# Patch tokens, LN1 and QKV of an early-fusion transformer: two stages written as one, by groups of images

## The chip, the cores and the metric

The kernel runs on one core of one Trainium2 chip. The metric is device time in microseconds (us) of one execution, lower is better; a kernel's time is the median of several executions.

## The reference, cut to what matters

```python
h = tok(x, W, b, cls_token)              # 16 images, 36 patches of 768 numbers each -> 256 channels, one cls row ahead
h = concatenate([h, txt], axis=1)        # + 77 text rows: (16, 114, 256)
h = h + attn0(layernorm(h), ...)         # 16 heads of 16; QKV, causal softmax, projection
h = h + moe(layernorm(h), ...)           # 8 experts, top 2
h = h + attn1(layernorm(h), ...)
h = h + ffn1(layernorm(h), ...)

# attn0, its first lines
x_proj = x @ Wqkv + bqkv
q = x_proj[:, :, :C].reshape(B, n_head, T, hd)
k = x_proj[:, :, C:2 * C].reshape(B, n_head, T, hd)
v = x_proj[:, :, 2 * C:].reshape(B, n_head, T, hd)
```

All arrays are float32. The change touches the first line up to q, k and v; the rest of the kernel is the same in both versions.

## The kernel before, in words

The state `H` (the tile h) stays in SBUF as 114 token rows on the partitions by 16 images by 256 channels. Rows 0 to 36 of an image are the cls row and its 36 patches, rows 37 to 113 its text. The images are taken in four groups of four (`G`, `GB`). The program is a chain of blocks; inside a block each engine has a queue written out by hand, and between two blocks all engines meet at a barrier.

**First block (lines 119 to 166), tokens.** SyncE loads, in this order: six pieces of the token weights `TW`, each followed by the piece of the first group's patches that meets it; the second group's patches; the first half of `h_base` (all 114 rows: patch bias and cls token in rows 0 to 36, text below); the patches of groups three and four; the second half of `h_base`; the identity. The patches stand transposed in SBUF, 128 of the 768 numbers of a patch on the partitions, and 128 columns for two images (64 each, of which 37 are used). TensorE holds such a piece of 128 columns as the weights and streams 256 columns of `TW` past it (line 148): 12 matmuls a group, which the profile counts as 24 passes, since a float32 matmul is two. The result is token rows on the partitions. VectorE adds them to the rows that were loaded into `H` (line 162), one image at a time, and gathers the statistics of LN1 (line 165).

**Second block (lines 210 to 308), LN1 and QKV.** SyncE loads the QKV weights and the mask after the barrier (line 217). VectorE turns the statistics of all 16 images into mean and variance (line 105), ScalarE takes one square root for all (line 113), VectorE the reciprocal (line 108), then the normalised rows (line 256). TensorE transposes them, 8 transposes a group (line 285); ScalarE moves the result to SBUF (line 240). When all four groups are there, TensorE makes K, V and Q for all 16 images: eight head pairs `n`, each of three chunks of 8 matmuls with 456 columns (line 293), of which four run side by side on 32 output partitions each. ScalarE moves each K/V chunk with its bias (line 244), VectorE each Q chunk (line 269) and then a copy with the two heads of the pair swapped (line 272). GpSimd adds the projection's bias to `H`, group by group (line 230).

The waits that order it:

```python
pe.wait_ge(xnT_ready, G * KT)                          # line 288: QKV after the last transpose
dve.wait_ge(h_loaded[g // 2], 32)                      # line 157: the loaded rows, before the first add
act.wait_ge(aggregated, 1)                             # line 112: one square root, after all 16 images
```

## Time and profile before

| | |
|---|---|
| median of 3 runs | 779.26 us (774.27 to 781.43) |
| the profiled execution | 782.41 us, its span 780.5 us |
| TensorE, matmuls, busy | 632.9 us, 81% of the span |
| VectorE busy | 386.4 us, 50% |
| ScalarE busy | 375.4 us, 48% |
| GpSimd busy | 215.1 us, 28% |

The profile is one execution. The span runs from the first to the last instruction. PE is TensorE's matmuls, PEld its weight loads (they overlap), DVE is VectorE, ACT ScalarE, POOL GpSimd, SPq SyncE's queue of loads. PEclk is the granted TensorE clock, 1.00 for 2.4 GHz and 0.50 for 1.2 GHz. In a row of the timeline the first number is the start and the second the duration, in us; in brackets stands how long the engine had been idle and who released it. L148 is line 148 of the kernel. In a table of groups the duration of one instruction is in ns.

### The profile page before, as it was taken

To read this page: it belongs to the slowest core of one execution; us is meant where nothing else is said; L and a number is where in the kernel's file an instruction comes from. 1 tells how busy PE (TensorE), PEld (TensorE's weight loads), DVE (VectorE), ACT (ScalarE), POOL (GpSimd) and SP (SyncE) were. 2 spreads that over 40 slices of the span, in tenths; PEclk is the share of its full clock that TensorE was granted. 3 is DMA by queue.
4 is the path that set the end of the run, shared out by engine and by line. 5 is a ranking of instruction groups with operands and counts; after the bars stand their busy time and mean duration, and the time that the engine had idled before them with its cause. 6 is when DMAs were issued, how large, how long until landed. Compare 5 with 4: busy or idle time off the path is not lost. (4 is left out here: it accounts for less than half of the span.)

```text
span 780.5 us, 15286 instructions
## 1 busy us (share of the span) xinstructions
PE 632.9 (81%) x4550; PEld 488.8 (63%) x4551; DVE 386.4 (50%) x1087; ACT 375.4 (48%) x904; POOL 215.1 (28%) x253
## 2 busy tenths in 40 slices
PE   6789788988857129999999999899188757987995
PEld 4644466666647018889998999799055445644553
DVE  0667677878552951111211111111442687589994
ACT  0045467556522415556655666465143635455452
POOL 0050000000000112333433433333230814056654
PEclk8989999999975558999999999999686588777555
DMA  7220000000024801452254323612400000000000
GB/s 237 67 83 1 2 2 2 2 1 3 2 92 147 279 7 32 119 179 40 35 150 118 69 34 103 194 34 34 110 1 0 0 1 1 0 12 18 24 18 25
DMA packets 25743, 44.44 MB, mean 57 GB/s; under 512 B 4937, under 2 KB 21025, under 8 KB 23426
## 3 DMA queue, kind: packets, MB, share of 16 engines
q1 hardware_dynamic: 19126, 34.72, 13.6%
q0 software_dynamic: 6576, 9.19, 6.9%
q8 instruction: 24, 0.39, 0.2%
q14 instruction: 17, 0.14, 0.1%
HBM read 33.51 MB, written 10.38 MB: 56 GB/s over the span
## 5 line engine op out<-in xcount | busy, mean ns | idle before, releaser
L974 PE MATMUL bank<-gathered_T,w 128*128 128x128 f32 x1056 | 128.5, 281 | 9.0 <-issue 8.2
L974 PEld LDWEIGHTS bank<-gathered_T,w 128*128 128x128 f32 x1056 | 126.4, 196 | 13.4 <-issue 10.4
L983 PE MATMUL bank<-w,hidden 128*128 128x256 f32 x528 | 124.9, 379 | 0.0
L922 ACT ACTIVATE hidden<-bank,b 128x128 f32<-128x128 f32 x264 | 95.0, 368 | 28.2 <-PE bank L974 12.2
L983 PEld LDWEIGHTS bank<-w,hidden 128*128 128x128 f32 x528 | 95.2, 190 | 10.2
L947 DVE TENSOR_TENSOR expert_out<-bank,b 128x256 f32<-128x256 f32 x33 | 14.0, 425 | 152.2 <-PE bank L983 130.6
L883 POOL DMA_INDIRECT h_rows<-weighted,scatter_tokens x34 | 54.3, 1598 | 36.8 <-DVE weighted L949 35.9
L922 ACT ACT_TABLE_LOAD x33 | 42.3, 1283 | 22.3 <-issue 19.9
L361 ACT ACTIVATE probs_T<-bank 114x456 f32<-114x456 f32 x64 | 34.8, 545 | 33.4 <-PE bank L491 33.4
L622 POOL MEMSET zero_rows<- 128x264 f32 x1 | 0.3, 318 | 170.0 <-POOLq L352 170.0
L409 DVE TENSOR_REDUCE row_max<-bank 114x4 f32<-114x456 f32 x64 | 40.0, 624 | 13.9 <-PE bank L475 13.9
L413 DVE TENSOR_TENSOR probs<-bank,row_max 114x456 f32<-114x456 f32 x64 | 40.5, 633 | 6.1
L877 POOL DMA_INDIRECT gathered<-x_rows,gather_tokens x35 | 35.3, 1007 | 28.4 <-POOL gather_tokens L894 27.5
L357 ACT ACTIVATE probs<-probs 114x456 f32<-114x456 f32 x64 | 37.2, 581 | 9.3 <-DVE probs L413 9.3
L913 ACT ACTIVATE gathered_T<-bank 128x256 f32<-128x256 f32 x34 | 13.1, 384 | 57.4 <-PE bank L962 57.4
L934 DVE COPY weights_next<-gathered 128x8 f32<-128x8 f32 x34 | 11.4, 335 | 57.1 <-DMA gathered<-x_rows,gather_tokens 37.8
L491 PE MATMUL bank<-identity,probs 114*114 114x114 f32 x256 | 35.1, 271 | 4.4 <-ACT y_normed_T L376 3.3
L1520 DVE MATCH_REPLACE8 score_rest<-top_exp,score_rest 114x256 f32<-114x256 f32 x96 | 38.5, 408 | 0.0
L1514 DVE MAX8 top_exp<-score_rest 114x8 f32<-114x256 f32 x96 | 35.7, 413 | 0.1
L148 PE MATMUL bank<-tok_w,patches_T 128*128 128x256 f32 x96 | 26.5, 444 | 7.7 <-DMA patches_T<-in_patches 7.7
L491 PEld LDWEIGHTS bank<-identity,probs 114*114 114x114 f32 x256 | 25.3, 136 | 9.9 <-ACT y_normed_T L376 4.0
L894 POOL CAST gather_tokens<-token_by_block 128x1 int32 (+1 forms) x34 | 6.3, 185 | 91.5 <-PE bank L962 91.5
(218 smaller groups left out, 1145.7 us busy)
## 6 DMA issues: line engine op xcount, KB each, us to landing
w<-in_w SPq DMA_DIRECT2D x16, 1024.0 KB, 7.2
patches_T<-in_patches SPq DMA_DIRECT2D x3, 768.0 KB, 12.2
x_rows<-moe_rows SPq DMA_DIRECT2D x1, 1848.0 KB
h<-in_h_base SPq DMA_DIRECT2D x2, 896.0 KB
h_rows<-h SPq DMA_DIRECT2D x1, 1792.0 KB
h<-h_rows SPq DMA_DIRECT2D x4, 448.0 KB
out<-out_tile SPq DMA_DIRECT2D x16, 112.0 KB
b<-in_b SPq DMA_DIRECT2D x8, 128.0 KB, 7.2
```

The source lines that it names most:

```text
L357: act.activation(PR[:, n % 2, b, :], PR[:, n % 2, b, :], ACT.Exp, scale=HD ** -0.5).then_inc(p_ready, 1)
L361: act.activation(PTR[:, n % 2, b, :], t_bank("p", n, b)[0:T, 0:GT], ACT.Copy).then_inc(t_moved, 1)
L409: dve.tensor_reduce(MX[:, b, :], s, AX.X, ALU.max).then_inc(max_made, 1)
L413: dve.tensor_tensor(PR[:, n % 2, b, :].rearrange("p (h s) -> p h s", h=HQ), s, MX[:, b, :].rearrange("p (h a) -> p h a", a=1).to_broadcast ...
L491: mm = pe.transpose(into[0:T, h * T:h * T + T], PR[:, n % 2, b, h * T:h * T + T], ID[0:T, 0:T])
L877: pool.indirect_dma_start(GX[:], None, x_rows, bass.IndirectOffsetOnAxis(ap=IG[:], axis=0)).then_inc(gathered, 16)
L883: pool.indirect_dma_start(h_rows, bass.IndirectOffsetOnAxis(ap=IS[:], axis=0), YW[:], None, compute_op=ALU.add).then_inc(scattered, 16)
L922: act.activation(HB[:, i, :], bank[i % 4][:, at:at + 128], ACT.Gelu, bias=B1[:, s, i:i + 1]).then_inc(hid_ready, 1)
L974: mm = pe.matmul(bank[i % 4][:, at:at + 128], W1[:, s, k, i * 128:i * 128 + 128], GXT[:, k, :], start=k == 0, stop=k == KT - 1)
L983: mm = pe.matmul(bank[5][:, 0:C], HB[:, i, :], W2[:, s, i, :], start=i == 0, stop=i == HT - 1)
L1514: dve.max(E8[:, s, r, :], REM[:, s, r, :]).then_inc(top, 1)
L1520: dve.match_replace(REM[:, s, r, :], E8[:, s, r, :], src[:, s, r, :], 0.0).then_inc(top, 1)
```

## The change

The two blocks become one, and the work in it goes by groups of images:

- Tokens the other way round: a 128 x 128 piece of `TW` is the weights, and the 148 used columns of a group (4 images of 37) stream past it. It is again 12 matmuls a group. The result has channels on the partitions; ScalarE copies it to SBUF (`move_patches`), TensorE transposes it back to rows (`tokens_to_rows`, 8 transposes a group).
- The rows 0 to 36 of `h_base` are loaded once, as `BASE` (37 x 256), and VectorE adds them to the tokens of two images at a time on the way to `H`; only text rows are loaded into `H`.
- LN1 goes by groups: statistics, mean and variance, square root, reciprocal, a shift of -mean/std. The normalised rows are made by ScalarE instead of VectorE (`normalise`).
- QKV of the first three head pairs is made in two halves, one for groups 0 and 1, one for groups 2 and 3, with 228 columns each (`PARTS`); the other five pairs stay whole.
- ScalarE's queue issues the loads of the first group's patches, SyncE's all others, the QKV weights too, without a barrier ahead of them.

The diff, cut to its core:

```diff
-mm = pe.matmul(bank[2 * (g % 2) + q][:, 0:C], PT[:, g, q, k, :], TW[:, k, :], start=k == 0, stop=k == PK - 1)
-dve.tensor_tensor(rows, bank[2 * (g % 2) + j // 2][at:at + NP + 1, 0:C], rows, ALU.add).then_inc(tok_added, 1)
-dve.tensor_scalar(XN2[:, g % 2, j, :], H[:, b, :], MV[:, b, 0:1], RS[:, b:b + 1], ALU.subtract, ALU.mult).then_inc(xn_ready, 1)
-pe.wait_ge(xnT_ready, G * KT)
...
+            PARTS = [(n, 0, 2) for n in range(3)] + [(n, 2, G) for n in range(3)] + [(n, 0, G) for n in range(3, NH // 2)]
...
+    def text_rows(i):
+        at = slice(i * 2 * GB, (i + 1) * 2 * GB)
+        for first, end in ((NP + 1, NP + 1 + 64), (NP + 1 + 64, T)):
+            sp.dma_start(H[first:end, at, :], h_base[first:end, at, :]).then_inc(h_loaded[i], 16)
+    for k in range(PK):
+        sp.dma_start(TW[:, k, :], tok_w[:, k, :]).then_inc(tok_w_loaded[k], 16)
+    sp.dma_start(ID[:], ident).then_inc(consts_loaded, 16)
+    sp.dma_start(BASE[:], h_base[0:NP + 1, 0, :]).then_inc(consts_loaded, 16)
+    sp.dma_start(PT[:, 1], patches[1]).then_inc(patches_loaded, 16)
+    text_rows(0)
+    for g in range(2, G):
+        sp.dma_start(PT[:, g], patches[g]).then_inc(more_patches_loaded[g - 2], 16)
+    text_rows(1)
+    for dst, src in ((WQ, wq), (BQ, bq)):
+        sp.dma_start(dst[:], src).then_inc(wq_loaded, 16)
+    for dst, src in ((WKV, wkv), (BKV, bkv)):
+        sp.dma_start(dst[:], src).then_inc(wkv_loaded, 16)
+    for dst, src in ((BP, bproj), (MF, mask4), (WP, wproj)):
+        sp.dma_start(dst[:], src).then_inc(late_loaded, 16)
...
+    def move_patches(g):
+        for o in range(KT):
+            act.wait_ge(tok_in_psum, g * KT + o + 1)
+            if g >= 2:
+                act.wait_ge(rows_in_psum, (g - 2) * 2 + 2)
+            act.activation(XP[:, g % 2, o, :], bank[2 * (g % 2) + o][:, 0:GB * (NP + 1)], ACT.Copy).then_inc(tok_moved, 1)
+    def root(g):
+        bs = slice(g * GB, g * GB + GB)
+        act.wait_ge(aggregated, g + 1)
+        act.activation(SD[:, bs], MV[:, bs, 1], ACT.Sqrt, bias=EP[0:T, :]).then_inc(std_made, 1)
+    def normalise(g):
+        act.wait_ge(shift_made, g + 1)
+        if g >= 2:
+            act.wait_ge(xnT_in_psum, (g - 1) * KT)
+        for j in range(GB):
+            b = g * GB + j
+            act.activation(XN2[:, g % 2, j, :], H[:, b, :], ACT.Identity, bias=NM[:, b:b + 1], scale=RS[:, b:b + 1]).then_inc(xn_ready, 1)
+    def move_xT(g):
         for k in range(KT):
             act.wait_ge(xnT_in_psum, g * KT + k + 1)
+            act.activation(XTA[:, k, :, g, :], bank[6 + k][:, 0:GT].rearrange("p (b t) -> p b t", t=T), ACT.Copy).then_inc(xnT_ready, 1)
+    def move_kv(i):
+        n, first, end = PARTS[i]
+        if i == 0:
+            act.wait_ge(wkv_loaded, 16 * 2)
+        for o in range(2):
+            c = 2 * n + o
+            act.wait_ge(kv_in_psum, 2 * i + o + 1)
+            act.activation(KVA[:].rearrange("p g (t c) -> p g t c", c=NH)[:, first:end, :, c],
+                           bank[o][:, 0:(end - first) * T].rearrange("p (g t) -> p g t", t=T),
+                           ACT.Identity, bias=BKV[:, c:c + 1]).then_inc(kv_made, 1)
+    for k in range(PK):
+        act.dma_start(PT[:, 0, :, k, :], patches[0][:, :, k, :]).then_inc(tok_w_loaded[k], 16)
+    move_patches(0)
+    move_patches(1)
+    root(0)
+    normalise(0)
+    root(1)
+    normalise(1)
+    move_xT(0)
+    move_patches(2)
+    move_xT(1)
+    move_patches(3)
+    root(2)
+    normalise(2)
+    move_kv(0)
+    move_xT(2)
+    root(3)
+    normalise(3)
+    move_kv(1)
+    move_xT(3)
+    for i in range(2, len(PARTS)):
+        move_kv(i)
...
+    def add_rows(g):
+        for q in range(2):
+            b = g * GB + 2 * q
+            rows = H[0:NP + 1, b:b + 2, :]
+            dve.wait_ge(rows_in_psum, g * 2 + q + 1)
+            dve.tensor_tensor(rows, bank[4 + q][0:NP + 1, :].rearrange("p (b c) -> p b c", c=C),
+                              BASE[:].rearrange("p (a c) -> p a c", a=1).to_broadcast([NP + 1, 2, C]), ALU.add).then_inc(tok_added, 1)
+    def norm_stats(g):
+        if g % 2 == 0:
+            dve.wait_ge(h_loaded[g // 2], 32)
+        for b in range(g * GB, g * GB + GB):
+            dve.wait_ge(tok_added, b // 2 + 1)
+            ins = dve.bn_stats(ST[:, b, :], H[:, b, :])
+        ins.then_inc(stats_made, 1)
+        dve.wait_ge(stats_made, 2 * g + 1)
+        for b in range(g * GB, g * GB + GB):
+            ins = dve.bn_aggr(MV[:, b, :], ST[:, b, :])
+        ins.then_inc(aggregated, 1)
+    def shift(g):
+        bs = slice(g * GB, g * GB + GB)
+        dve.wait_ge(std_made, g + 1)
+        dve.reciprocal(RS[:, bs], SD[:, bs]).then_inc(stats_made, 1)
+        dve.wait_ge(stats_made, 2 * g + 2)
+        dve.scalar_tensor_tensor(out=NM[:, bs], in0=MV[:, bs, 0], scalar=-1.0, in1=RS[:, bs],
+                                 op0=ALU.mult, op1=ALU.mult).then_inc(shift_made, 1)
+    dve.wait_ge(consts_loaded, 32)
     dve.tensor_copy(IB[:], ID[:])
+    add_rows(0)
+    norm_stats(0)
+    shift(0)
+    add_rows(1)
+    norm_stats(1)
+    shift(1)
+    add_rows(2)
+    add_rows(3)
+    norm_stats(2)
+    shift(2)
+    norm_stats(3)
+    shift(3)
...
+        def part(k, o):
+            moving = PT[:, g, :, k, :].rearrange("p q (j t) -> p q j t", j=2)[:, :, :, 0:NP + 1]
+            return pe.matmul(bank[2 * (g % 2) + o][:, 0:GB * (NP + 1)], TW[:, k, o * 128:o * 128 + 128], moving, start=k == 0, stop=k == PK - 1)
...
+    def tokens_to_rows(g):
+        pe.wait_ge(tok_moved, g * KT + KT)
+        for q in range(2):
+            if g:
+                pe.wait_ge(tok_added, (g - 1) * 2 + q + 1)
+            for j in range(2):
+                at = (2 * q + j) * (NP + 1)
+                for o in range(KT):
+                    mm = pe.transpose(bank[4 + q][0:NP + 1, j * C + o * 128:j * C + o * 128 + 128], XP[:, g % 2, o, at:at + NP + 1], ID[:, :])
+            mm.then_inc(rows_in_psum, 1)
+    def transpose_x(g):
         pe.wait_ge(xn_ready, g * GB + GB)
         for k in range(KT):
+            if g:
+                pe.wait_ge(xnT_ready, (g - 1) * KT + k + 1)
             for b in range(GB):
+                mm = pe.transpose(bank[6 + k][:, b * T:b * T + T], XN2[:, g % 2, b, k * 128:k * 128 + 128], ID[0:T, 0:T])
             mm.then_inc(xnT_in_psum, 1)
...
+    def part(i):
+        n, first, end = PARTS[i]
+        pe.wait_ge(xnT_ready, end * KT)
+        if i:
+            pe.wait_ge(kv_made, 2 * i - 1)
+        else:
+            pe.wait_ge(wkv_loaded, 16 * 2)
+            pe.wait_ge(tok_moved, G * KT)
+        chunk(bank[0], WKV[:, :, n * 64:n * 64 + 32], first, end, kv_in_psum)
+        if i >= 2:
+            pe.wait_ge(q_made, 2 * i - 3)
         else:
             pe.wait_ge(odd_w_made, 2)
+        chunk(bank[2 + i % 2], WQP[:, :, n, :], first, end, q_in_psum)
+        if i:
+            pe.wait_ge(kv_made, 2 * i)
+        chunk(bank[1], WKV[:, :, n * 64 + 32:n * 64 + 64], first, end, kv_in_psum)
+    patches_to_tokens(0)
+    pe.wait_ge(consts_loaded, 32)
+    patches_to_tokens(1)
+    tokens_to_rows(0)
+    tokens_to_rows(1)
+    patches_to_tokens(2)
+    transpose_x(0)
+    tokens_to_rows(2)
+    patches_to_tokens(3)
+    transpose_x(1)
+    tokens_to_rows(3)
+    part(0)
+    transpose_x(2)
+    part(1)
+    transpose_x(3)
+    for i in range(2, len(PARTS)):
+        part(i)```

What stands on two engines, before and after. First TensorE from the start of the program up to the first whole chunks of QKV. Before (patches_T are the weights, tok_w streams):

```order
L137 UNCONDITIONAL_BRANCH
L148 MATMUL bank<-tok_w,patches_T 128x256 x48
L124 UNCONDITIONAL_BRANCH
L276 UNCONDITIONAL_BRANCH
L285 MATMUL bank<-identity,attn_x 128x114 x32
L293 MATMUL bank<-attn_x_T,wkv 32x456 x8
L293 MATMUL bank<-attn_x_T,wq_pairs 32x456 x8
```

After, the same place (patch_rows_T is the tile `XP`, the tokens with channels on the partitions):

```order
L351 MATMUL bank<-patches_T,tok_w 128x148 x24
L374 MATMUL bank<-identity,patch_rows_T 37x128 x16
L351 MATMUL bank<-patches_T,tok_w 128x148 x12
L383 MATMUL bank<-identity,attn_x 128x114 x8
L374 MATMUL bank<-identity,patch_rows_T 37x128 x8
L351 MATMUL bank<-patches_T,tok_w 128x148 x12
L383 MATMUL bank<-identity,attn_x 128x114 x8
L374 MATMUL bank<-identity,patch_rows_T 37x128 x8
L389 MATMUL bank<-attn_x_T,wkv 32x228 x8
L389 MATMUL bank<-attn_x_T,wq_pairs 32x228 x8
L389 MATMUL bank<-attn_x_T,wkv 32x228 x8
L383 MATMUL bank<-identity,attn_x 128x114 x8
```

The tokens of groups three and four, the way back to rows and the transposes of LN1 now stand between each other, and half chunks of QKV stand ahead of the transposes of group three.

Then ScalarE, from the start to its first K/V chunks. Before:

```order
L113 ACT_TABLE_LOAD
L113 ACTIVATE ln_std<-ln_mean_var,eps 114x16
L240 ACTIVATE attn_x_T<-bank 128x4x114 x8
L244 ACTIVATE kv_T_all<-bank,bkv 128x456 x16
```

After, from its second square root on:

```order
L228 ACTIVATE ln_std<-ln_mean_var,eps 114x4
L236 ACTIVATE attn_x<-h,ln_shift,ln_rstd 114x256 x4
L241 ACTIVATE attn_x_T<-bank 128x4x114 x2
L223 ACTIVATE patch_rows_T<-bank 128x148 x2
L241 ACTIVATE attn_x_T<-bank 128x4x114 x2
L223 ACTIVATE patch_rows_T<-bank 128x148 x2
L228 ACTIVATE ln_std<-ln_mean_var,eps 114x4
L236 ACTIVATE attn_x<-h,ln_shift,ln_rstd 114x256 x4
L250 ACTIVATE kv_T_all<-bank,bkv 128x228 x2
L241 ACTIVATE attn_x_T<-bank 128x4x114 x2
L228 ACTIVATE ln_std<-ln_mean_var,eps 114x4
L236 ACTIVATE attn_x<-h,ln_shift,ln_rstd 114x256 x4
```

ScalarE had 8 copies ahead of its K/V chunks; now it has the normalised rows of all images and the token copies too, and the token copies of groups three and four stand behind the normalised rows and transposes of earlier groups.

## Rows read from the trace of the kernel before

**Rows 1.** Stretches of time: start:end, length, busy time by engine, clock, DMA.

```profile
core 0: us, PE busy (x) PEld busy (x) DVE busy (x) ACT busy (x) POOL busy (x), PEclk, DMA share, GB/s
...
14.00:15.40 1.40, 0.00 (x0) 0.00 (x0) 0.00 (x0) 0.00 (x0) 0.00 (x0) 0.72 1.00 268
15.40:20.50 5.10, 5.09 (x12) 4.11 (x13) 1.06 (x3) 0.00 (x0) 0.00 (x0) 0.50 1.02 328
...
24.00:34.20 10.20, 10.18 (x48) 8.61 (x46) 5.85 (x16) 0.00 (x0) 0.00 (x0) 1.00 0.03 11
...
41.20:45.00 3.80, 3.74 (x19) 3.46 (x20) 3.02 (x10) 2.09 (x4) 0.00 (x0) 0.50 0.62 217
45.00:46.00 1.00, 0.88 (x7) 0.66 (x5) 0.95 (x3) 0.60 (x3) 0.00 (x0) 0.84 0.10 37
...
47.80:84.30 36.50, 36.50 (x384) 14.92 (x384) 24.11 (x22) 16.68 (x15) 9.00 (x4) 1.00 0.01 1
```

**Rows 2.** Timeline of QKV: its first pieces, its end, the next stage.

```profile
47.79 1.74 PE L293 MATMUL bank<-attn_x_T,wkv 128*32 128x456 f32 x16 [0.78 <-ACT attn_x_T L240]
49.32 1.74 PE L293 MATMUL bank<-attn_x_T,wq_pairs 128*32 128x456 f32 x16
49.65 1.08 ACT L244 ACTIVATE kv_T_all<-bank,bkv 128x456 f32<-128x456 f32 x1 [2.01 <-PE bank L293]
...
84.32 2.18 DVE L272 STREAM_SHUFFLE q_T_all<-q_T_all 128x456 f32<-128x456 f32 x1
87.03 0.95 PE L471 MATMUL bank<-mask,identity_bf 114*114 114x456 bf16 x4 [2.31 <-PEq L213]
87.91 1.07 PE L475 MATMUL bank<-kv_T_all,q_T_all 16*114 16x114 f32 x32
```

**Rows 3.** Timeline of the loads and the tokens.

```profile
0.75 0.41 SPq L128 DMA_DIRECT2D tok_w<-in_tok_w  x1
...
8.09 0.60 SPq L131 DMA_DIRECT2D patches_T<-in_patches  x1
...
15.41 18.77 PE L148 MATMUL bank<-tok_w,patches_T 128*128 128x256 f32 x72 [3.44 <-DMA patches_T<-in_patches]
...
29.11 1.78 DVE L162 TENSOR_TENSOR h<-bank,h 37x256 f32<-37x256 f32 x4 [2.16 <-PE bank L148]
34.22 1.78 DVE L162 TENSOR_TENSOR h<-bank,h 37x256 f32<-37x256 f32 x4 [2.02 <-PE bank L148]
35.92 1.39 DVE L165 BATCH_NORM_STATS2 ln_stats<-h 114x6 f32<-114x256 f32 x4
37.84 1.17 DVE L105 BATCH_NORM_AGGREGATE ln_mean_var<-ln_stats 114x2 f32<-114x6 f32 x16 [0.53 <-PEq L124]
39.10 0.31 ACT L113 ACTIVATE ln_std<-ln_mean_var,eps 114x16 f32<-114x16 f32 x1
39.73 2.67 DVE L256 TENSOR_SCALAR attn_x<-h,ln_mean_var,ln_rstd 114x256 f32<-114x256 f32 x8
41.26 5.75 PE L285 MATMUL bank<-identity,attn_x 114*128 114x114 f32 x32 [7.08 <-DVE attn_x L256]
```

**Rows 4.** Timeline of TensorE in the expert stage, 2.4 GHz.

```profile
303.22 3.73 PE L974 MATMUL bank<-gathered_T,w 128*128 128x128 f32 x32
306.79 1.89 PE L983 MATMUL bank<-w,hidden 128*128 128x256 f32 x8
308.52 0.38 PE L962 MATMUL bank<-identity,gathered 128*128 128x128 f32 x2
```

**Rows 5.** Groups by line: count, busy us, mean ns, idle before.

```profile
L413 DVE TENSOR_TENSOR probs<-bank,row_max 114x456 f32<-114x456 f32 x64 | 40.5, 633 | 6.1
L365 ACT ACTIVATE v_rows<-bank 114x256 f32<-114x256 f32 x16 | 6.1, 380 | 3.7 <-PE bank L484 3.7
L240 ACT ACTIVATE attn_x_T<-bank 128x456 f32<-128x456 f32 x8 | 4.2, 551 | 4.0 <-PE bank L285 3.9
L1442 ACT ACTIVATE score_top<-score_top,score_sum_recip 114x256 f32<-114x256 f32 x32 | 14.5, 500 | 28.2 <-POOL score_top L1402 28.2
```

More of the change, by code:

```diff
@@ L215, in _ @@
                     def _(sp):
-                        for dst, src in ((WKV, wkv), (WQ, wq), (BKV, bkv), (BQ, bq), (WP, wproj), (BP, bproj), (MF, mask4)):
-                            sp.dma_start(dst[:], src).then_inc(attn_w_loaded, 16)
+                        def text_rows(i):
[17 more added lines that the diff above has]
+                            sp.dma_start(dst[:], src).then_inc(late_loaded, 16)
                     @block.gpsimd
@@ L235, in _ @@
                     def _(act):
-                        on_scalar(act)
-                        for g in range(G):
+                        def move_patches(g):
[4 more added lines that the diff above has]
+                                act.activation(XP[:, g % 2, o, :], bank[2 * (g % 2) + o][:, 0:GB * (NP + 1)], ACT.Copy).then_inc(tok_moved, 1)
@@ L238, in _ @@
+                        def move_xT(g):
                             for k in range(KT):
                                 act.wait_ge(xnT_in_psum, g * KT + k + 1)
-                                act.activation(XTA[:, k, :, g, :], bank[4 + 2 * (g % 2) + k][:, 0:GT].rearrange("p (b t) -> p b t", t=T), ACT.Copy).then_inc(xnT_ready, 1)
-                        act.wait_ge(attn_w_loaded, 16 * n_loads)
-                        for c in range(NH):
-                            act.wait_ge(kv_in_psum, c + 1)
-                            act.activation(KVA[:].rearrange("p g (t c) -> p g t c", c=NH)[:, :, :, c], bank[c % 2][:, 0:GT].rearrange("p (g t) -> p g t", t=T),
-                                           ACT.Identity, bias=BKV[:, c:c + 1]).then_inc(kv_made, 1)
@@ L265, in _ @@
                         dve.wait_ge(odd_b_made, 2)
-                        for n in range(NH // 2):
-                            dve.wait_ge(q_in_psum, n + 1)
-                            qa = QA[:].rearrange("p g (t c) -> p g t c", c=NH)
-                            dve.tensor_scalar(qa[:, :, :, 2 * n], bank[2 + n % 2][:, 0:GT].rearrange("p (g t) -> p g t", t=T),
+                        qa = QA[:].rearrange("p g (t c) -> p g t c", c=NH)
+                        for i, (n, first, end) in enumerate(PARTS):
+                            dve.wait_ge(q_in_psum, i + 1)
+                            dve.tensor_scalar(qa[:, first:end, :, 2 * n], bank[2 + i % 2][:, 0:(end - first) * T].rearrange("p (g t) -> p g t", t=T),
@@ L270, in _ @@
                                               BQP[:, n:n + 1], None, ALU.add).then_inc(q_made, 1)
-                            dve.wait_ge(q_made, 2 * n + 1)
-                            dve.stream_shuffle(qa[:, :, :, 2 * n + 1], qa[:, :, :, 2 * n], swap).then_inc(q_made, 1)
-                        dve.wait_ge(q_made, NH)
-                        dve.wait_ge(mask_made, 1)
+                            dve.wait_ge(q_made, 2 * i + 1)
+                            dve.stream_shuffle(qa[:, first:end, :, 2 * n + 1], qa[:, first:end, :, 2 * n], swap).then_inc(q_made, 1)
@@ new lines, in tokens_to_rows @@
+                        def tokens_to_rows(g):
[5 more added lines that the diff above has]
+                                    at = (2 * q + j) * (NP + 1)
+                                    for o in range(KT):
+                                        mm = pe.transpose(bank[4 + q][0:NP + 1, j * C + o * 128:j * C + o * 128 + 128], XP[:, g % 2, o, at:at + NP + 1], ID[:, :])
+                                mm.then_inc(rows_in_psum, 1)
@@ L286, in _, with chunk @@
                                 mm.then_inc(xnT_in_psum, 1)
-                        pe.wait_ge(attn_w_loaded, 16 * n_loads)
-                        pe.wait_ge(xnT_ready, G * KT)
-                        def chunk(into, w, in_psum):
+                        def chunk(into, w, first, end, in_psum):
                             for k in range(KT):
                                 for j in range(GB):
-                                    mm = pe.matmul(into[32 * j:32 * j + 32, 0:GT], w[:, k], XTA[:, k, j].rearrange("p g t -> p (g t)"),
+                                    mm = pe.matmul(into[32 * j:32 * j + 32, 0:(end - first) * T], w[:, k], XTA[:, k, j, first:end, :].rearrange("p g t -> p (g t)"),
@@ L311, in early_fusion, with psb @@
+                        transpose_x(1)
[5 more added lines that the diff above has]
+                        for i in range(2, len(PARTS)):
+                            part(i)
+            def psb(name, shape, dt=F32):
+                return p2.enter_context(nc.sbuf_tensor(name, shape, dt))
             PR = psb("probs", [T, 2, GB, GT])
```

118 lines of the change are left out of this document (42 added, 76 removed).

## Prediction

> **What bounds the kernel now.** I read four views of the stage, in this order.
>
> The table of stretches [rows 1] shows where TensorE works without a gap: from 47.8 to 84.3 us it is busy 36.50 of 36.50 us at a clock of 1.00. That is QKV, 24 chunks of 1.53 us (47.79 to 49.32 [rows 2]). Nothing in the change makes QKV shorter; the number of columns stays. So the change can pay only by letting QKV run unbroken from an earlier moment.
>
> The end of QKV [rows 2] is VectorE's last swap, 84.32 + 2.18 = 86.50 us, and the next stage's first matmul at 87.03. Both versions end on the same kind of chunk, so this tail stays as it is.
>
> The timeline of the head [rows 3] shows what lies ahead of 47.8: the second group's patches are issued at 8.09 and let TensorE go at 15.41, 7.3 us later; three groups of tokens pass until 34.2; then TensorE stands idle for 7.08 us while VectorE finishes statistics, mean and variance, and normalised rows behind a barrier; then 5.75 us of transposes. ScalarE does nearly nothing there, 2.09 us of the 3.80 between 41.2 and 45.0 [rows 1].
>
> The clock column [rows 1] is the fourth thing. After 3.44 us without work before 15.41 [rows 3] it is 0.50, in which 12 passes of 256 columns took 5.1 us, 0.425 us each; at 2.4 GHz eight take 306.79 to 308.52, 0.216 each [rows 4]. So the low level doubles a pass. After the 7.08 us of idling the level is 0.50 again, and 0.84 in the microsecond from 45.0: it rose about 45.3, 4 us after the work began.
>
> **The change part by part.** The new block is a chain through all engines up to the last transposes of LN1 (group four); behind them TensorE has the rest of QKV in one piece. I add up the chain at 2.4 GHz, from the landing of the second group's patches, then ask what the clock takes.
>
> *Landing.* SyncE issued one load every 0.61 us (12 from 0.75 to 8.09 [rows 3]). The second group's patches are now its ninth load, behind six weight pieces, the identity and the constant rows, since ScalarE issues the first group's: about 5.7. With the 7.3 us that this load took before, it lands at 13.0. Bounds: the 2.46 MB up to its end at 328 GB/s [rows 1] from 0.75 on give 8.3; the old landing is 15.4. I take 13.0, the same load's own time.
>
> A rule of the Trainium skill stands against this part: "DMA: Bandwidth & Descriptors", in its section on why a DMA increments its semaphore by 16, says that a load runs on the largest number of engines up to 16 that divides its slowest dimension; 37 rows have none but 1. By it the constant rows would put 37 KB on one engine of sixteen, by a sixteenth of the measured rate 1.9 us ahead of the second group's patches there, and the sum below would end 1.9 us later. No load of the kernel before has such a shape, so no row speaks to it.
>
> *Tokens.* A pass has 148 columns instead of 256. Passes of 128 columns with a 128 x 128 weight load each go every 0.112 us (32 from 303.22 to 306.79), those of 256 every 0.216 [rows 4], so one of 148 takes about 0.128. 24 are 3.07 us, against 5.11 (34.22 - 29.11 [rows 3]). The weights aren't kept from pass to pass: every pass has another 128 x 128 piece, and only columns are saved. Of the 2.04 us a group saves, the 8 new transposes back take 8 x 0.112 = 0.90.
>
> *VectorE.* An add of 37 x 512: 456 columns take 0.633 [rows 5], so 0.71, and two make a group, 1.42 against 1.78. Statistics stay at 1.39 a group, mean and variance are a quarter of 1.17, 0.35 with its latency.
>
> *ScalarE.* Copy of 148 columns: 0.380 for 256 and 0.551 for 456 [rows 5] give 0.29, taken as 0.30. A normalised row, scale and bias from a tile, is in no row: VectorE's took 2.67/8 = 0.33 [rows 3], and ScalarE's scaling by a tile 0.50 for the same 256 columns [rows 5]. I take 0.45, near ScalarE's own row; 1.80 a group. A root is at most 0.31 [rows 3]; root, reciprocal, shift and their handovers are taken as 0.80. From TensorE to a reader it is 0.33 us (49.32 to 49.65 [rows 2]), elsewhere about 0.1.
>
> The chain, each step behind the last, in us after the landing:
> 1. Tokens of group two 3.07; first half of group one's way back 0.45 + 0.33; adds 1.42, statistics 1.39, mean and variance 0.35; the small steps 0.80: 7.8.
> 2. VectorE does group two while ScalarE normalises group one: 1.42 + 1.39 + 0.35 + 0.80; normalise group two 1.80: 13.6.
> 3. Only now ScalarE reaches the transposes of group one and the tokens of group three: 2 x 0.55 + 2 x 0.30 + 0.1: 15.4. TensorE, whose next instruction is that way back to rows, waits about 5 us.
> 4. Way back 0.90, tokens of group four 3.07, transposes of group two 0.80 and a handover 0.1: 20.2; ScalarE's four copies again, partly beside them: 22.0.
> 5. Way back of group four, first half, 0.88 with handovers; adds 1.42; VectorE has the adds of group four ahead of the statistics of group three: 1.74; small steps 0.80, normalise 1.80: 28.6. In this time TensorE has only the first half part of QKV, 2.3 us.
> 6. ScalarE: two half copies of K/V (half of 1.08 to 1.16, taken as 0.6) and two of transposes, 2.3; small steps 0.80; normalise 1.80: 33.5. Last transposes and handover 0.9: 34.4.
>
> So the last transposes end at 13.0 + 34.4 = 47.4. Two of the six half parts of QKV lie before, 2 x 2.28 us; of 36.5 us 31.9 are left, to 79.3; with the tail of 2.2 us the stage ends at 81.5 instead of 86.5: 5.0 us won, all at 2.4 GHz. Beside these remaining parts ScalarE (1.2 of 2.28 a half) and VectorE (3.3 / 2 of 2.28) have room, and GpSimd's bias too; the first table load of ScalarE hides behind the loads. The 0.55 MB of constant rows that are no longer loaded and the earlier QKV weights cost and give nothing: 6.9 MB in all at 328 GB/s are in by 22 us, before the half parts start.
>
> *The clock.* TensorE's own pieces on the chain are 3.07 + 0.45 + 4.77 + 0.45 + 0.80 = 9.5 us, and low they cost as much again. Low throughout, with a QKV that starts low and loses up to 2.8 us (5.6 us at half speed, as from 15.4 on), would be 12.3. No cost at all would need a clock that outlives the gaps. I take 3.8: the tokens of group two start after a gap like that before 15.41 (+2.2), step 4 after 5 us of idling (+1.6). Net -5.0 + 3.8 = -1.2 us. The profiled execution has 782.4 (a span of 780.5 and 1.9 around it), so 781.2; the median of the runs stands 3.1 below that execution, which makes 778.1.
>
> The Trainium skill, "TensorE: Matmul & The Clock Gate", Part 4, holds that transposes don't count as activity for the clock. By it the head with its 64 transposes would lean to the low level. Here the trace disagrees: from 41.2 to 45.3 TensorE ran nothing but transposes [rows 1, 3], and the clock rose.
>
> **The rivals.**
> - *A real gain.* The clock stays high through the gaps (-5.0) and the landing comes nearer the bytes, 10.6 (-2.4): -7.4, 771.9. With normalised rows at VectorE's 0.33 the three groups on the chain give 12 x 0.12 = 1.4 more: 770.5. For it: SyncE is relieved of six loads. Against it: the gap of step 3 is longer than the one that lowered the clock before 15.41.
> - *Slower: the head never leaves 1.2 GHz.* Bursts of 1 to 5 us with gaps of 2 to 5, the place is steps 1 to 6 and the first half parts, the price 12.3 - 5.0 = +7.3: 786.6; with the landing at 15.4, 789.0. It decides from about 5 us of doubled TensorE work on. For it: 0.50 in both starts of the kernel before. Against it: each time the level rose within 4 to 6 us of work.
> - *Slower: narrow chunks don't halve.* If a half chunk of 228 columns took the 1.53 us of a whole one, the 18 half chunks cost 18 x 0.765 = 13.8 us more, 791.9. Against it: passes of 114 columns, four at a time, went every 0.03 us (32 in 1.07 [rows 2]), and halves need one every 0.048.
>
> **How the numbers follow.** The forecast, level within a few us, gets 0.61; the real gain 0.20; the low head 0.15; the narrow chunks 0.04. About 1% (7.8 us) is what a measurement can tell from no change. Faster by more needs the gain's further half: 0.10. Slower by more is the low head with the late landing, 0.04, and the narrow chunks, 0.04: 0.08. Within 1%: 0.82. The range runs from the gain at 771 to the low head short of its full price, 786.
>
> **What would show it.** Right: TensorE lets the second group's tokens go about 13, idles some 5 us before the way back of group three, and QKV runs unbroken from 50 to 52 with the stage's end near 85. Wrong: landing by 10 or past 15; 1.00 in the clock column from 13 on; ScalarE's normalised rows away from 0.45; more than 0.8 us for a half chunk; a gap in TensorE behind the last transposes.

## The result, and the profile after

| | before | changed |
|---|---|---|
| median of 20 runs each, side by side | 781.46 us | 783.11 us |
| ratio, with its 95% interval | | 1.0052, 1.0029 to 1.0076 |
| forecast, as a change of the time | | -1.2 us |
| the profiled execution | 782.41 us | 782.85 us, its span 781.0 |

The changed kernel is slower by a few tenths of a per cent, where a small gain was forecast. It stayed within 1% and inside the range; the sign was wrong. The ratio is taken over the fast runs alone, without one execution of 1219.57 us of the kernel before, and so is not the quotient of the medians.

The stretches of the stage in the changed kernel, to be held against [rows 1] (start:end, length, busy time by engine, granted clock, DMA):

```profile
11.28:14.87 3.59, 0.00 (x0) 0.03 (x1) 0.00 (x0) 0.29 (x1) 0.00 (x0) 1.00 1.00 197
14.87:19.80 4.93, 4.93 (x26) 4.92 (x27) 0.00 (x0) 0.29 (x1) 0.00 (x0) 0.65 1.04 315
19.80:32.80 13.00, 7.77 (x57) 6.75 (x55) 7.16 (x25) 7.55 (x16) 1.90 (x4) 0.84 0.66 163
32.80:41.00 8.20, 7.14 (x61) 6.47 (x64) 1.92 (x4) 1.36 (x4) 4.06 (x2) 0.83 0.00 0
41.00:51.80 10.80, 7.66 (x100) 4.78 (x92) 7.12 (x30) 7.67 (x17) 3.27 (x2) 0.84 0.01 3
51.80:86.07 34.27, 32.43 (x433) 14.14 (x432) 24.77 (x28) 17.74 (x21) 1.51 (x1) 1.00 0.01 1
```

From 51.8 on TensorE is without a gap up to VectorE's last steps. From 14.87 to 51.80 it works 27.5 of 36.9 us (4.93 + 7.77 + 7.14 + 7.66), and the clock is below 1.00 in each of these four stretches. TensorE's timeline has the steps:

```profile
14.87 4.93 PE L351 MATMUL bank<-patches_T,tok_w 128*128 128x148 f32 x24 [3.60 <-DMA patches_T<-in_patches]
22.08 3.20 PE L351 MATMUL bank<-patches_T,tok_w 128*128 128x148 f32 x24
26.19 1.00 PE L383 MATMUL bank<-identity,attn_x 114*128 114x114 f32 x8 [0.91 <-ACT attn_x L236]
31.08 1.93 PE L374 MATMUL bank<-identity,patch_rows_T 128*37 128x128 f32 x8 [3.89 <-ACT patch_rows_T L223]
32.80 4.52 PE L351 MATMUL bank<-patches_T,tok_w 128*128 128x148 f32 x24
45.74 1.78 PE L383 MATMUL bank<-identity,attn_x 114*128 114x114 f32 x8 [3.06 <-ACT attn_x L236]
50.88 1.00 PE L383 MATMUL bank<-identity,attn_x 114*128 114x114 f32 x8
51.81 0.98 PE L389 MATMUL bank<-attn_x_T,wkv 128*32 128x228 f32 x16
```

The same 24 passes take 3.20 us (group three, at 22.08) and 4.93 or 4.52 us (groups two and four, each behind a gap): the low clock, seen directly. The gap of 3.89 us at 31.08 is the wait of step 3. Its cause stands on ScalarE, where the copies of group three's tokens, in PSUM since 25.3, come behind the second group's normalised rows and the first group's turned rows:

```profile
27.73 2.07 ACT L236 ACTIVATE attn_x<-h,ln_shift,ln_rstd 114x256 f32<-114x256 f32 x4 [0.45 <-DVE ln_shift L305]
29.71 0.96 ACT L241 ACTIVATE attn_x_T<-bank 128x456 f32<-128x456 f32 x2
30.57 0.46 ACT L223 ACTIVATE patch_rows_T<-bank 128x148 f32<-128x148 f32 x2
```

The end of the stage, beside [rows 2]: the last swap begins at 83.88 instead of 84.32.

```profile
83.88 2.19 DVE L337 STREAM_SHUFFLE q_T_all<-q_T_all 128x456 f32<-128x456 f32 x1
90.11 0.63 DVE L530 TENSOR_REDUCE row_max<-bank 114x4 f32<-114x456 f32 x1 [4.04 <-PE bank L596]
```

So in these two profiles the stage ends 0.43 us earlier, and still the kernel is slower. The experiments ask why.

### The profile page after: what moved, and what is told of

The parts are those of the page before. It is cut to its first block and busy times, and to the rows that moved or that the text cites. A ratio compares the mean times of both kernels' runs of the same rounds, so it can differ in the third digit from the quotient of the medians.

```text
span 781.0 us, 15672 instructions
## 1 busy us (share of the span) xinstructions
PE 632.4 (81%) x4726; PEld 493.4 (63%) x4727; DVE 381.3 (49%) x1078; ACT 388.3 (50%) x938; POOL 215.4 (28%) x254
## 5 line engine op out<-in xcount | busy, mean ns | idle before, releaser
L530 DVE TENSOR_REDUCE row_max<-bank 114x4 f32<-114x456 f32 x64 | 39.9, 624 | 17.0 <-PE bank L596 17.0
L534 DVE TENSOR_TENSOR probs<-bank,row_max 114x456 f32<-114x456 f32 x64 | 40.5, 633 | 6.1
L1563 ACT ACTIVATE score_top<-score_top,score_sum_recip 114x256 f32<-114x256 f32 x32 | 14.5, 500 | 27.9 <-POOL score_top L1523 27.9
```

Of the source, the lines that this page charges most:

```text
L530: dve.tensor_reduce(MX[:, b, :], s, AX.X, ALU.max).then_inc(max_made, 1)
L534: dve.tensor_tensor(PR[:, n % 2, b, :].rearrange("p (h s) -> p h s", h=HQ), s, MX[:, b, :].rearrange("p (h a) -> p h a", a=1).to_broadcast ...
```

## The experiments

"Last chunk" below is the start of VectorE's last swap of QKV; 2.2 us later the stage ends.

**1. Both kernels again, and with the seam filled.** First theories: A, the clock falls more often in the gap between QKV and attention; B, the head ends later in most executions; C, the difference is chance. Two kernels unchanged, two with three dummy matmuls behind the last QKV chunk, into a bank that nothing reads:

```diff
+for _ in range(3):
+    pe.matmul(bank[5][:, 0:400], WKV[:, 0, 0:128], XTA[:, 0, 0].rearrange("p g t -> p (g t)")[:, 0:400], start=True, stop=True)
```

b_again: 

> The kernel before, unchanged, for a second profile and more times. Theory A (the clock falls in the gap between QKV and attention, and does so in more executions of the changed kernel): attention starts at a clock of 1.00 here, the first row_max of attention near 89 us, the time within 0.3% of the other runs of before. Theory B (the head of the changed kernel ends later in most executions than in the profiled one): the stage of before ends again at 86.5 us, give or take 0.5. Theory C (the two profiles differ by chance, and so do the stages behind): this second profile differs from the first by 3 us or more somewhere between 87 and 230 us.

a_again: 

> The changed kernel, unchanged, for a second profile. Theory A: QKV's last swap ends near 86 us as in the first profile, the clock column between 86 and 105 us shows 0.5 to 0.7 again, the end of attention comes 1 to 4 us later than in before. Theory B: QKV's last swap ends at 88 to 91 us, since the clock falls at other places of the head. Theory C: the stage ends near 86 and attention starts at 1.00, so the dip of the first profile was chance.

b_seam: 

> Before with three matmuls of 400 columns more (2.0 us at 2.4 GHz, into a bank that nobody reads) behind the last chunk of QKV, so that TensorE's gap ahead of attention is 0.5 us instead of 2.7. Theory A: attention always starts high; before loses little there, so its time falls by 0 to 1.5 us. Theory B: no difference, within 0.5 us. Theory C: falls by as much as a_seam does, 1 to 3 us.

a_seam: 

> The changed kernel with the same three matmuls behind its last chunk of QKV. Theory A: the time falls by 3 to 5 us below the changed kernel's, to before's or under it, and the clock between 86 and 105 us is 1.00. Theory B: the time stays 4 us above before's. Theory C: falls by 1 to 3 us, as b_seam does.

Measured against the kernel before: b_again 1.0015 (0.9984 to 1.0046), a_again 1.0005 (0.9971 to 1.0039), b_seam 0.9993 (0.9964 to 1.0023), a_seam 1.0024 (0.9993 to 1.0055). None of the four differs by more than its interval. But the profile of b_again, the same kernel as in [rows 2, 3], shows another head:

```profile
13.66 16.01 PE L148 MATMUL bank<-tok_w,patches_T 128*128 128x256 f32 x72 [1.94 <-DMA patches_T<-in_patches]
36.75 6.31 PE L285 MATMUL bank<-identity,attn_x 114*128 114x114 f32 x32 [7.08 <-DVE attn_x L256]
80.32 2.19 DVE L272 STREAM_SHUFFLE q_T_all<-q_T_all 128x456 f32<-128x456 f32 x1
```

The 72 passes begin 1.75 us earlier, take 16.01 us in place of 18.77, and the last chunk comes at 80.32, 4.0 us before that of the profile I predicted from.

As they were put down, all three theories missed. A wanted a_seam 3 to 5 us below the changed kernel; its ratio, 1.0024, lies between the changed kernel's own (1.0005 and 1.0052), although attention's first four matmuls now ran high (0.95 us, against 1.65 in the changed kernel's first profile). And the clock falls there in before too: from 80 to 110 us it is 0.77 in b_again, as in both profiles of the changed kernel, and with the seam filled both kernels still have a low stretch (0.89 from 80 to 112 us). B wanted before's stage to end near 86.5 again and the changed kernel's at 88 to 91; they ended at 82.5 and 84.3. C wanted two profiles of before to differ by 3 us or more behind 87 us; they differ by 4.0 us, but in the head. What is left is the core of B, that the heads differ from execution to execution and the changed kernel's may end later on average.

**2. Both heads at one clock.** Dummy matmuls where TensorE idles in the head, into banks that nothing reads; what is computed for the output stays.

In b_warm the first line stands behind groups one and four of the tokens, the second ahead of LN1's transposes:

```diff
+for _ in range(6): pe.matmul(bank[6][:, 0:C], PT[:, 0, 0, 0, :], TW[:, 0, :], start=True, stop=True)
+for _ in range(12): pe.matmul(bank[0][:, 0:128], ID[:], ID[:], start=True, stop=True)
```

In a_warm `keep_clock` issues matmuls of 148 columns:

```diff
 patches_to_tokens(0)
+keep_clock(bank[7], 8)
...
 transpose_x(0)
+keep_clock(bank[2], 10)
...
 part(0)
+pe.wait_ge(tok_added, G * 2)
+keep_clock(bank[5], 8)
```

b_warm: 

> The kernel before, with dummy matmuls of 256 columns put on TensorE where it idles in the head: 6 behind the first and the fourth group of the tokens, 12 of 128 columns ahead of LN1's transposes, all into banks that nothing reads then. They compute nothing that is used. Theory 'the two heads are alike at one clock': the clock stays up from about 13 us on, the second group's 72 passes take 16.0 us as they did in one of the earlier profiles, and the last QKV chunk begins at 80 to 81 us (it has been at 80.3, 82.9 and 84.3 in the three profiles of this kernel); the time is about 1 us lower, 0.998 to 1.000 of the kernel before. Rival 'before has a shorter head at any clock': the last chunk begins before 79 us. Rival 'the clock of the head does not matter behind it': the head ends earlier but the time is the same within 0.2%.

a_warm: 

> The changed kernel, with dummy matmuls of 148 columns in the three gaps of TensorE in the head: 8 behind the first group's passes, 10 behind the first turn of rows for QKV, 8 behind the first QKV part, all into banks that nothing reads then. They compute nothing that is used. Theory 'the two heads are alike at one clock': the last QKV chunk begins at 81 to 82.5 us (it has been at 83.9, 82.1 and 83.7), so within 1.5 us of where it begins in the kernel before with its own fill, and the time is 0.999 to 1.003 of the kernel before. Theory 'ScalarE's queue bounds the chain': little of it is gained at all, since the third group's way back waits for ScalarE's copies and not for TensorE; the last chunk begins at 82.5 to 84, with the normalised rows of group three still begun near 43 us. Rival 'the clock is all of it': the last chunk begins before 80.

Measured: b_warm 780.60 us, ratio 1.0007 (0.9974 to 1.0041); a_warm 777.48 us, ratio 0.9937 (0.9907 to 0.9967). The granted clock is 1.00 in both heads from 12 to 80 us. b_warm:

```profile
14.53 15.70 PE L148 MATMUL bank<-tok_w,patches_T 128*128 128x256 f32 x72
79.41 2.19 DVE L275 STREAM_SHUFFLE q_T_all<-q_T_all 128x456 f32<-128x456 f32 x1
```

and a_warm:

```profile
14.39 3.27 PE L351 MATMUL bank<-patches_T,tok_w 128*128 128x148 f32 x24 [0.99 <-DMA patches_T<-in_patches]
28.92 1.07 PE L378 MATMUL bank<-identity,patch_rows_T 128*37 128x128 f32 x8 [1.33 <-ACT patch_rows_T L223]
46.98 0.98 PE L393 MATMUL bank<-attn_x_T,wkv 128*32 128x228 f32 x16
78.99 2.19 DVE L337 STREAM_SHUFFLE q_T_all<-q_T_all 128x456 f32<-128x456 f32 x1
```

At one clock the two heads are alike: from the second group's first pass to the last chunk 64.88 us before, 64.60 changed. My second theory, that ScalarE's queue leaves the fill nothing to gain, was wrong in that: the last chunk came 4.3 us earlier than in the changed kernel's mean (83.30, table below), as the rival "the clock is all of it" had it. For b_warm the last chunk came a little before the 80 to 81 of "alike at one clock", and the rival "the clock of the head does not matter behind it" has its sign: the head ends 2.5 us before the mean of the kernel before (81.9, table below), and the time is the same. Hence experiment 5. In b_warm the second group's passes start right behind the fill, without a wait, so the fill may have held them up; the chain is counted from their start.

**3. ScalarE's order.** In the changed kernel only ScalarE's queue is altered; a_order_warm has the dummy matmuls too.

```diff
 normalise(0)
+move_patches(2)
 root(1)
 normalise(1)
 move_xT(0)
-move_patches(2)
-move_xT(1)
 move_patches(3)
+move_xT(1)
```

a_order: 

> The changed kernel with one thing altered on ScalarE: its copies of the third group's patches stand ahead of the second group's root and normalised rows, and those of the fourth group ahead of the second group's turned rows. Theory 'ScalarE's queue bounds the chain': the third group's way back begins near 27 us in place of 31.1, its normalised rows near 38 in place of 43.6, the last QKV chunk begins 4 to 6 us earlier than in the changed kernel (77 to 79 us), and the time is 0.992 to 0.997 of the kernel before, faster than both. Rival 'VectorE bounds it': the statistics of groups three and four stand behind the adds, the normalised rows move by under 2 us and the time is that of the changed kernel, 1.000 to 1.005. Rival 'the clock takes it back': the head ends 4 us earlier and the time moves by under 1 us, since the next stage starts at 1.2 GHz for longer.

a_order_warm: 

> Both alterations of the changed kernel together: ScalarE's copies of groups three and four earlier, and the dummy matmuls in TensorE's gaps. Theory 'ScalarE's queue bounds the chain, and the clock adds to it': the last QKV chunk begins at 75.5 to 78 us, 1 to 2 us earlier than with the order alone, and the time is 0.990 to 0.996 of the kernel before. If the order alone does nothing, this does what the dummy matmuls alone do.

Measured: a_order 774.32 us, ratio 0.9902 (0.9865 to 0.9938); a_order_warm 774.45 us, 0.9917 (0.9889 to 0.9945). Both are faster than both kernels. In a_order (VectorE's statistics of group three, ScalarE's normalised rows, the last chunk):

```profile
27.04 1.04 PE L374 MATMUL bank<-identity,patch_rows_T 128*37 128x128 f32 x8
32.38 1.28 DVE L285 TENSOR_TENSOR h<-bank,patch_bias 37x512 f32<-37x512 f32 x2 [3.42 <-PE bank L374]
33.59 1.39 DVE L293 BATCH_NORM_STATS2 ln_stats<-h 114x6 f32<-114x256 f32 x4
36.17 2.07 ACT L236 ACTIVATE attn_x<-h,ln_shift,ln_rstd 114x256 f32<-114x256 f32 x4 [0.44 <-DVE ln_shift L305]
76.30 2.18 DVE L337 STREAM_SHUFFLE q_T_all<-q_T_all 128x456 f32<-128x456 f32 x1
```

The way back of group three starts at 27.04, without a wait, where it stood at 31.08. The last chunk comes 7.0 us before the changed kernel's mean. So the order of one in-order queue held the chain, and the wait of step 3 was no property of the work.

With the clock held at 1.00 as well (a_order_warm) the last chunk comes at 76.11, only 0.2 earlier and not 1 to 2, and no more time is gained. Here the fill itself stands in the way. ScalarE has copied group three by 24.23, but TensorE has ten dummy matmuls, 20 passes, ahead of the way back:

```profile
23.78 0.45 ACT L223 ACTIVATE patch_rows_T<-bank 128x148 f32<-128x148 f32 x2
24.76 2.71 PE L368 MATMUL bank<-patches_T,tok_w 128*128 128x148 f32 x20
27.31 1.03 PE L378 MATMUL bank<-identity,patch_rows_T 128*37 128x128 f32 x8
```

In a_order the low clock makes the second group's passes take 6.00 us, where they take 3.27 with the fill. The fill wins these 2.7 us and gives them back ahead of the way back, which starts at 27.31 against 27.04. What the order would give at one clock without that delay is not shown.

**4. One part undone, one load moved, one more queue.** a_whole makes all QKV chunks whole, behind the last transposes; a_base issues the constant rows behind the second group's patches; a_order_dve adds to a_order the third group's statistics ahead of the fourth group's adds.

```diff
-PARTS = [(n, 0, 2) for n in range(3)] + [(n, 2, G) for n in range(3)] + [(n, 0, G) for n in range(3, NH // 2)]
+PARTS = [(n, 0, G) for n in range(NH // 2)]
```

In a_base TensorE's wait for the constants moves behind `patches_to_tokens(1)` as well:

```diff
-sp.dma_start(BASE[:], h_base[0:NP + 1, 0, :]).then_inc(consts_loaded, 16)
 sp.dma_start(PT[:, 1], patches[1]).then_inc(patches_loaded, 16)
+sp.dma_start(BASE[:], h_base[0:NP + 1, 0, :]).then_inc(consts_loaded, 16)
```

a_order_dve, on top of a_order:

```diff
 add_rows(2)
-add_rows(3)
 norm_stats(2)
 shift(2)
+add_rows(3)
 norm_stats(3)
```

a_whole: 

> The changed kernel with one part undone: the first three QKV chunks are whole again (456 columns), so all of QKV stands behind the last transposes, on TensorE and in ScalarE's queue. Theory 'the half chunks earn what they move into the gaps': 6 half chunks of three 0.95 us pieces, 2.4 us for each of two parts, stood ahead of the last transposes, and the last QKV chunk begins 3 to 5 us later than in the changed kernel (86 to 88 us in place of 82.1 to 83.9); the time is 1.005 to 1.010 of the kernel before, and so 3 to 5 us over the changed kernel. Rival 'the chunks only fill gaps that end with ScalarE': without the kv copies in ScalarE's queue the last transposes come 2 us earlier, the last chunk begins 2 us later or less, and the time is 1.002 to 1.005.

a_base: 

> The changed kernel with one load moved: the 37 constant rows of 37 KB are issued behind the second group's patches and not ahead of them, and TensorE waits for the constants behind the second group's passes. Theory 'the 37 rows hold up the landing' (the rival of the term Landing): the second group's passes begin 1 to 2 us earlier, at 12 to 13 us in place of the 12.8 to 14.9 of the profiles so far (12.83, 13.67, 13.83, 14.87). Theory 'the landing is set by the bytes ahead of it and varies by itself': it stays within 12.8 to 14.9. By either the time is that of the changed kernel within 2 us (1.000 to 1.005 of the kernel before), since the first rows of h are then later by as much as the constant rows land later.

a_order_dve: 

> The changed kernel with ScalarE's copies earlier, as before, and on VectorE the third group's statistics and shift ahead of the fourth group's adds. In the profile with ScalarE's order alone the third group's adds end at 28.96 us and its statistics begin at 33.59, behind the fourth group's adds. Theory 'the next thing that holds the chain is VectorE's queue': the third group's normalised rows begin near 33.5 us (36.17 with ScalarE's order alone), the fourth group's near 38 (40.76), the last QKV chunk begins at 73 to 74 us (76.3 and 76.1), and the time is 0.984 to 0.990 of the kernel before, 2 to 4 us under that with ScalarE's order alone. Rival 'VectorE then waits for ScalarE's root ahead of the adds, and loses it again': the fourth group's normalised rows come no earlier, the last chunk begins at 75.5 to 77, and the time is 0.988 to 0.994.

Measured: a_whole 789.27 us, 1.0113 (1.0059 to 1.0168); a_base 782.34 us, 1.0022 (0.9991 to 1.0053); a_order_dve 772.31 us, 0.9898 (0.9862 to 0.9934).

The half chunks are the part of the change that pays: without them the last chunk begins at 90.70, 7.4 us behind the changed kernel's mean and more than the 3 to 5 expected, for the last transposes run at the low clock, QKV begins low behind them (0.94 from 52 to 80 us in the table of stretches), and all of it is still to come:

```profile
50.42 1.78 PE L381 MATMUL bank<-identity,attn_x 114*128 114x114 f32 x8 [3.34 <-ACT attn_x L236]
90.70 2.18 DVE L335 STREAM_SHUFFLE q_T_all<-q_T_all 128x456 f32<-128x456 f32 x1
```

a_base let the second group go at 13.40. That misses the 12 to 13 of "the 37 rows hold up the landing" and lies inside the 12.83 to 14.87 of the kernels with the constant rows ahead. As the landing spreads over 2 us by itself, one profile doesn't decide between the two.

a_order_dve did in the profile what its theory said, with the normalised rows of groups three and four at 32.81 and 37.55 (36.17 and 40.76 in a_order), and the last chunk 3.65 us earlier again:

```profile
28.12 1.39 DVE L293 BATCH_NORM_STATS2 ln_stats<-h 114x6 f32<-114x256 f32 x4
32.81 2.08 ACT L236 ACTIVATE attn_x<-h,ln_shift,ln_rstd 114x256 f32<-114x256 f32 x4 [0.85 <-DVE ln_shift L305]
37.55 2.07 ACT L236 ACTIVATE attn_x<-h,ln_shift,ln_rstd 114x256 f32<-114x256 f32 x4 [0.70 <-DVE ln_shift L305]
72.65 2.19 DVE L337 STREAM_SHUFFLE q_T_all<-q_T_all 128x456 f32<-128x456 f32 x1
```

Its time is the lowest of all, but by the ratio it can't be told from a_order: the interval reaches into the theory's range (0.984 to 0.990) and the rival's (0.988 to 0.994).

**5. Once more, for the spread.**

b_third: 

> The kernel before, a third time, on the same chip as the three kernels beside it. Theory 'the head of the kernel before varies with the clock, and the profile that was predicted from was its slowest': the last QKV chunk begins between 80.3 and 84.3 us (the three so far: 84.3, 80.3 and 82.9), nearer 82 than 84. Rival 'the first profile is typical': 83.5 or more.

a_third: 

> The changed kernel, a third time. Theory 'its head varies as well, about a mean a little later': the last QKV chunk begins at 82 to 84 us (so far 83.9, 82.1, and 83.7 and 82.4 in two kernels whose head differs little), TensorE's clock low in three stretches, and the time is 1.001 to 1.005 of the kernel before. Rival 'the two kernels do not differ': 0.998 to 1.001.

b_warm2: 

> The kernel before with the dummy matmuls, a second time. Its time was that of the kernel before (1.0007) although its head, at 2.4 GHz throughout, ended 3.1 us earlier than the mean of the three profiles without them. Theory 'that profile was lucky, the fill does not keep the clock up in every execution': a low stretch stands in the head this time, the last chunk begins at 80.5 us or later, and the time is 0.998 to 1.001. Rival 'the fill holds and the gain is lost behind the head': 1.00 throughout the head, the last chunk at 79.4 again, and the time 0.998 to 1.001. Rival 'the first timing was off': 0.994 to 0.998.

a_warm2: 

> The changed kernel with the dummy matmuls, a second time. Theory 'the heads are alike at one clock, and the changed kernel loses by its gaps': 1.00 throughout the head, the last chunk begins within 0.7 us of 79.0, and the time is 0.992 to 0.998 of the kernel before. Rival 'the first timing was off': 0.998 to 1.002, as for the kernel before with its fill.

Measured: b_third 781.54 us, 0.9993 (0.9958 to 1.0028); a_third 783.86 us, 1.0035 (1.0008 to 1.0063); b_warm2 780.98 us, 0.9985 (0.9958 to 1.0012); a_warm2 777.02 us, 0.9957 (0.9930 to 0.9984). In b_third:

```profile
13.95 16.11 PE L148 MATMUL bank<-tok_w,patches_T 128*128 128x256 f32 x72 [1.75 <-DMA patches_T<-in_patches]
80.25 2.19 DVE L272 STREAM_SHUFFLE q_T_all<-q_T_all 128x456 f32<-128x456 f32 x1
```

The head is the kernel's own up to the fill in b_seam and a_seam, so there are four profiles of each. Starts, in us, from their timelines:

| profiles | second group's first pass | last chunk | from the one to the other | first row_max of attention (behind the fill in the seam kernels) | last row_max of attention |
|---|---|---|---|---|---|
| before (first, b_again, b_seam, b_third) | 15.41, 13.66, 14.50, 13.95 | 84.32, 80.32, 82.87, 80.25 | 68.9, 66.7, 68.4, 66.3 | 89.00, 86.02, 87.74, 86.56 | 207.28, 206.08, 207.14, 204.79 |
| changed (first, a_again, a_seam, a_third) | 14.87, 12.83, 13.67, 14.44 | 83.88, 82.14, 83.71, 83.45 | 69.0, 69.3, 70.0, 69.0 | 90.11, 87.70, 88.56, 89.60 | 209.88, 207.75, 207.95, 210.19 |
| b_warm, b_warm2 | 14.53, 14.46 | 79.41, 79.34 | 64.9, 64.9 | 84.09, 84.02 | 202.31, 203.79 |
| a_warm, a_warm2 | 14.39, 14.43 | 78.99, 78.97 | 64.6, 64.5 | 84.38, 85.30 | 204.37, 203.53 |

This is the answer for the head. At one clock the chain is 0.3 us shorter than before's (64.6 against 64.9). At the clock as granted, before pays 2.7 us on average (67.6 - 64.9) and the changed kernel 4.8 (69.3 - 64.6); its four chains (69.0 to 70.0) all lie above before's (66.3 to 68.9). Its second group comes 0.4 earlier (14.0 against 14.4): 2.1 - 0.3 - 0.4 = 1.4 us later at the last chunk, 83.3 against 81.9. At that point the two rows of the table overlap, so the 1.4 itself, like the 0.4, could be chance.

Behind the head the difference grows: 1.7 us at the first row_max of attention (89.0 against 87.3), 2.6 at the last (208.9 against 206.3), where all four of the changed kernel lie above all four of before. That is about what the timings with a clear sign give, 2.7 to 4.1 us (1.0035 and 1.0052). The 1.0 us inside attention goes with the clock from 80 to 110 us: 0.77, 0.77, 0.89, 0.72 in the changed kernel, 1.00, 0.77, 0.89, 0.89 before. So theory A may hold for a small part; with four profiles of each this part could be chance.

b_warm2 repeats b_warm, in head and in time. The fill held (1.00 from 12 to 80 us), so "that profile was lucky" falls. Its head ends 2.6 us before the mean of the four, and its time can't be told from that of the kernel before. That the gain is lost behind the head is not shown by this: 2.6 of 781 us would be a ratio of 0.9967, which the interval of b_warm2 (0.9958 to 1.0012) holds and that of b_warm (0.9974 to 1.0041) does not. At the last row_max the gain is still there, 203.1 against 206.3. From there to the end of the span the profiles of the table take 568 to 577 us, before alone 568 to 574, which hides 3 us. Where it goes, if it goes, and why the changed kernel's fill does show in its time, stays open.

## Why the prediction was wrong

The changed kernel's own stage ended where it was forecast, in part because errors cancelled. The comparison with before failed.

- *Landing.* 13.0 was taken, with 8.3 to 15.4 as bounds; it was 14.87 in the first profile and 14.0 on average. The Trainium skill's rule on 37 rows ("DMA: Bandwidth & Descriptors", why a DMA increments its semaphore by 16) would have made it 14.9, by the estimate of 1.9 us. Its first half shows in the changed kernel's first profile: the 37 rows are 37 packets of 1 KB there, one every 0.042 us from 8.78 to 10.30 and each 0.046 us long, so one behind the other. That they hold up the landing is neither borne out nor ruled out by a_base.
- *Tokens, VectorE, ScalarE.* 24 passes 3.20 us at 2.4 GHz (3.07 forecast), the way back 1.03 (0.90); from start to start they are 3.04 and 0.90 in a_warm, as forecast. Two adds took 1.28 (1.42), statistics 1.39, small steps 0.77 from the last mean and variance to the first normalised row (0.80). The normalised rows were the worst of them: 2.07 a group, not 1.80.
- *Steps 1 to 6.* 34.4 us from the landing to the end of the last transposes at 2.4 GHz; a_warm has 46.98 - 14.39 = 32.6. QKV's remainder 31.9; it was 83.88 - 51.81 = 32.1. The wait of step 3 was there, 3.89 us and not 5.
- *The clock.* 3.8 us taken, 4.8 measured on average, in the places named: the second group's tokens (4.93 against 3.20) and step 4 (1.93 against 1.04 and 4.52 against 3.20), and also the transposes at 45.74 (1.78 against 1.00), which were left out.
- *The stage's end* by these steps: 81.5 + 3.8 = 85.3. Measured 83.3 + 2.2 = 85.5, the mean of four. "QKV unbroken from 50 to 52" and "the stage's end near 85" held. That the sum is so close is partly luck: the landing came 1.0 later, the chain at 2.4 GHz was 1.8 shorter and the clock 1.0 dearer than taken.

The step that failed is "the stage ends at 81.5 instead of 86.5: 5.0 us won, all at 2.4 GHz". 86.5 was one execution, with the slowest of four heads: over them before's stage ends at 81.9 + 2.2 = 84.1. Of its 86.5, [rows 3] show the late landing (15.41; the four average 14.4), and [rows 1] the 5.1 us at 0.50; both were put down as the kernel's own. Of the 5.0 us "won", 2.4 were that landing against 13.0; the other 2.6 are one chain at 2.4 GHz (66.3 forecast) against one with its clock's bill in it (68.9). Then 3.8 us for the clock were taken off the changed kernel alone. With the mean, 85.3 - 84.1 = +1.2 us: the sign that was measured, and near the 1.4 us of the four profiles. A hint was on the table, though a weak one: that execution lay 3.1 us above the median of three runs, and I carried the difference over to the median without asking which stage held it. The median of 20 runs lies only 1.0 below it, and b_again's profile has its head 4.0 us earlier in an execution of 781.49 us.

The Trainium skill, "TensorE: Matmul & The Clock Gate", Part 1, says that how many matmuls run at the low level varies from run to run of one kernel, and that the ramp costs under 1% of a typical span. The traces agree: 72 passes took 16.0 to 18.8 us in four profiles, a spread of 2.8 us or 0.4% of the span. That was enough to turn the sign here.

Of the rivals, "the head never leaves 1.2 GHz" was nearer in kind and much too dear: the clock rose again behind every gap and cost 4.8 of the 12.3. The narrow chunks did halve, 0.79 us from 51.81 to the next at 52.60.

## What to carry to other kernels

A stage whose engine idles in bursts has no one length: a profile shows one draw of the clock. Before a few microseconds are claimed, take the stage's length from several executions, or work out both kernels at one clock and then the clock's bill for both. Work moved off TensorE into a chain of handovers between engines is paid for in gaps, and the gaps in clock. And in such a chain the first thing to look at is what stands ahead of the copy that the next producer waits for: moving two calls on ScalarE's in-order queue took the median from between 781.5 and 783.9 to 774.3 us, more than the change had cost.

## What was not expected of the hardware

- One kernel's head ended at 82.4 to 86.5 us in four executions. Its landing moved by 1.75 us, its 72 passes by 2.8, its 32 transposes by 0.8 (5.75 to 6.53).
- 24 to 26 dummy matmuls a kernel, placed in the gaps, held the granted clock at 1.00 from 12 to 80 us in all five profiles of kernels with them, and brought the changed kernel's median to 777.48 and 777.02 us from between 781.50 and 783.86; 4.3 us of that is seen in its head.
- The same fill took 2.6 us off before's head and nothing measurable off its time, twice. At the last row_max of attention it is still 3.3 us ahead; behind that the profiles of one kernel differ by more, and the question stays open.
